# Attention on one core: the maxima of the second lot transposed at step 4, the products with M and the key transposes one step sooner, and the normalising spread over two steps

## The diff under test

The transposes of the second lot of maxima go from step 0 to the end of step 4. The products with M (and the copy of their result to h0) go from steps 1 and 2 to steps 0 and 1, the key transposes from steps 3 and 4 to steps 2 and 3. On VectorE the statistics follow one step sooner, and the second half of the normalising comes one step after the first half instead of right behind it. One product for a maximum, which goes with the products with M, moves from step 2 to step 0. The load of the maxima stands behind the store of h0 and the next load of x. The waits for bank 7 follow the new order. No operation is added or taken away.

```diff
-LATE_MAX_AT = 0
-H0_AT = (1, 2)
-KEYS_AT = (3, 4)
+LATE_MAX_AT = 4
+H0_AT = (0, 1)
+KEYS_AT = (2, 3)
 NORM_AT = (5, 6)
@@ SyncE, sequence
-                load_max(b, par, 1)
                 if front:
                     store_h0(b + 2)
                 if ahead:
                     load_x(b + 3)
+                load_max(b, par, 1)
@@ VectorE, sequence
                                 normalise(b + 2, 0)
+                            if s == H0_AT[1] + 2 and front:
                                 normalise(b + 2, 1)
@@ TensorE, sequence
-                    if s == LATE_MAX_AT and main:
-                        if first:
-                            pe.wait_ge(a_m, 2 * b + 1)
-                        else:
-                            pe.wait_ge(v_nm, 3 * b - 1)
-                        max_transpose(b, 1)
                     if s in H0_AT and front:
                         i = H0_AT.index(s)
                         if i == 1:
                             pe.wait_ge(a_h0, 2 * (b + 2) + 1)
+                        elif first and main:
+                            pe.wait_ge(a_m, 2 * b + 1)
                         elif main:
-                            pe.wait_ge(a_m, 2 * b + 2)
+                            pe.wait_ge(v_nm, 3 * b - 1)
                         h0_tiles(b + 2, i, 0)
                         max_products(3)
                         h0_tiles(b + 2, i, 1)
@@
                         elif front:
                             pe.wait_ge(a_h0, 2 * (b + 2) + 2)
                         else:
-                            pe.wait_ge(a_m, 2 * b + 2)
+                            pe.wait_ge(v_nm, 3 * b - 1)
                         k_transpose(b + 1, KEYS_AT.index(s))
                     if s in NORM_AT and front:
-                        if s == NORM_AT[0]:
+                        if s == NORM_AT[0] and main:
+                            pe.wait_ge(a_m, 2 * b + 2)
+                        elif s == NORM_AT[0]:
                             pe.wait_ge(a_kt, 2 * (b + 1) + 2)
                         else:
                             wait_apart(pe, v_zl, 2 * (b + 2) + 1, passed)
                         z_transpose(b + 2, NORM_AT.index(s))
+                    if s == LATE_MAX_AT and main:
+                        if not last:
+                            pe.wait_ge(a_kt, 2 * (b + 1) + 2)
+                        else:
+                            pe.wait_ge(v_nm, 3 * b - 1)
+                        max_transpose(b, 1)
@@
                     if s == LAST_SUMS_AT and not first:
                         if front:
                             pe.wait_ge(a_x, 3 * (b + 2) + 1)
-                        elif not last:
-                            pe.wait_ge(a_kt, 2 * (b + 1) + 2)
                         else:
                             pe.wait_ge(a_m, 2 * b + 2)
                         o_transpose(b - 1, 2)
```

## The computation

```python
h = tok(x, ...)                                # 16 x 512 x 192
h = h + attn(layernorm(h), w_qkv, w_out)
h = h + ffn(layernorm(h), ...)

def attn(x, w_qkv, w_out):                     # scale = 192 ** -0.5
    q, k, v = jnp.split(x @ w_qkv, 3, axis=2)  # v is not used
    attn_score = jnp.einsum('binh,bjnh->bijn', q, k) * scale
    attn_weight = jax.nn.softmax(attn_score, axis=2)
    out = jnp.einsum('bijn,bjnh->binh', attn_weight, k)
    return out.reshape(B, S, W) @ w_out
```

## Where the time went without the edit

| what | value |
|---|---|
| time before, median of 3 | 1281.4 us (1280.87 to 1281.66) |
| profiled execution: time, span | 1280.39 us, 1278.7 us |
| granted TensorE clock over the span | 0.961 |
| TensorE matmuls busy (PE) | 1143.1 us, 89% |
| VectorE busy (DVE) | 902.6 us, 71% |
| ScalarE busy (ACT) | 721.9 us, 56% |
| GpSimd busy (POOL) | 402.5 us, 31% |

### Profiler output for the unedited kernel

How to read it: one execution, slowest core, us unless ns; L and a number is a source line. 1 busy time by engine, 2 the same in 40 slices (tenths; PEclk the granted TensorE clock), 3 DMA queues, 4 the chain that set the end, 5 groups by cost and what they waited for, 6 DMA issues and landing times.

```text
span 1278.7 us, 21429 instructions
## 1 busy us (share of the span) xinstructions
PE 1143.1 (89%) x6372; PEld 649.5 (51%) x6372; DVE 902.6 (71%) x2032; ACT 721.9 (56%) x991; POOL 402.5 (31%) x407
## 2 busy tenths in 40 slices
PE   1984679999999999999999999999998879999998
PEld 0883414334444444444444444444432359998898
DVE  4887587787787777877778787787774255666553
ACT  0761306666666666666666666666665655445552
POOL 7754351120120201202012021120201148767774
PEclk8998768999999999999999999999998979999999
DMA  6217450313334143251342314313212022222311
GB/s 186 78 53 233 103 146 26 118 45 125 95 72 122 53 105 103 70 124 53 95 111 62 124 62 86 117 57 113 83 43 82 13 87 75 74 74 79 98 57 37
DMA packets 95424, 113.12 MB, mean 88 GB/s; under 512 B 14289, under 2 KB 82608, under 8 KB 95376
## 3 DMA queue, kind: packets, MB, share of 16 engines
q1 hardware_dynamic: 91408, 103.08, 27.9%
q0 software_dynamic: 3968, 9.44, 2.7%
HBM read 66.07 MB, written 44.04 MB: 86 GB/s over the span
## 4 chain that ended last, share of the span: by engine, by line
PE 43%; issue 32%; DVE 9%; POOL 5%; ACT 2%; DMA 0%; POOLq 0%; DVEq 0%; SPq 0%; ACTq 0%
PE ps L1428 8%; PE ps L1119 7%; PE ps L1438 6%; PE ps L1088 6%; PE ps L1072 4%; PE ps L1106 4%; POOL part L776 3%; PE ps L1440 3%; DVE mx L962 3%; POOL rstd L764 2%; DVE part L958 1%; PE ps L1063 1%; PE ps L636 1%; PE ps L1140 1%; DVE zc L952 1%
## 5 line engine op out<-in xcount | busy, mean ns | idle before, releaser
L962 DVE TENSOR_REDUCE mx<-ps 128x1 f32<-128x512 f32 x768 | 515.8, 689 | 157.6 <-PE ps L1088 152.1
L861 ACT ACTIVATE wide<-ps 128x1024 f32<-128x1024 f32 x384 | 380.3, 1023 | 60.4 <-PE ps L1106 58.8
L1119 PE MATMUL ps<-wide,kaug 128*32 128x512 f32 x1536 | 204.4, 608 | 1.1 <-ACT wide L861 1.1
L1088 PE MATMUL ps<-k_even,q_even 96*128 96x512 bf16 x384 | 154.6, 405 | 11.5 <-DVE mx L962 10.4
L1088 PE MATMUL ps<-wide 96*128 96x512 bf16 x384 | 148.1, 387 | 8.5 <-DVE mx L962 7.1
L764 POOL TENSOR_TENSOR rstd<-ve,half 128x2 f32<-128x2 f32 x32 | 24.8, 776 | 365.1 <-DVE ve L937 365.1
L772 POOL TENSOR_TENSOR rest<-x,part 128x512 f32<-128x512 f32 x48 | 55.7, 1161 | 241.6 <-ACT part L836 241.6
L1327 POOL TENSOR_TENSOR act_lo<-wide,act_hi 128x512 fp32r<-128x512 f32 x96 | 121.9, 1302 | 4.4 <-ACT act_hi L1361 4.4
L1428 PE MATMUL ps<-zc,w0c 128*128 128x512 f32 x480 | 121.2, 405 | 2.0 <-DVE zc L650 2.0
L1358 ACT ACTIVATE wide<-ps,b 128x512 f32<-128x512 f32 x96 | 66.8, 696 | 99.1 <-PE ps L1428 99.1
L1106 PE MATMUL ps<-wide 98*128 98x512 bf16 x384 | 114.4, 381 | 2.9 <-ACT wide L861 2.9
(11 more groups left out here) (149 smaller groups left out, 1599.3 us busy)
## 6 DMA issues: line engine op xcount, KB each, us to landing
parts_d<-part SPq DMA_DIRECT2D x48, 384.0 KB, 2.6
wide<-parts_d SPq DMA_DIRECT2D x288, 64.0 KB, 2.5
q_even<-parts_d SPq DMA_DIRECT2D x144, 64.0 KB, 2.9
k_even<-parts_d SPq DMA_DIRECT2D x144, 64.0 KB, 3.0
h_d<-h SPq DMA_DIRECT2D x16, 384.0 KB, 2.4
y_d<-z_or_y SPq DMA_DIRECT2D x16, 384.0 KB, 2.8
lnxb<-lnx_d SPq DMA_DIRECT2D x15, 383.2 KB, 3.9
lnx_d<-wide POOLq DMA_DIRECT2D x8, 384.0 KB, 11.0
```

The source lines that it names most:

```text
L861: act.activation(E[:, u % 2, s % 4, :, :], ps[:, 2 * (s % 2):2 * (s % 2) + 2, :], ACT.Exp, scale=SCALE).then_inc(a_exp, 1)
L962: dve.tensor_reduce(mx[:, k % NT, k // NT:k // NT + 1], ps[:, 4 + k % 2, :], AX_X, ALU.max, negate=True).then_inc(v_mx, 1)
L1088: pe.matmul(ps[:, 4 + k % 2, :], qs[par][0:ST, h, t * P:(t + 1) * P], ks[par][0:ST, h, :], start=True, stop=True).then_inc(t_mx, 1)
L1119: last = pe.matmul(ps[32 * j:32 * j + 32, 6, :], kaug[par][:, t, 4 * (u // 2) + j, :], E[:, u % 2, j, i, :], start=(t == 0), stop=(t == NT ...
```

## Forecast, written ahead of the run

The prediction took TensorE to set the pace in attention. Waits of 2.15 us less 1.1 us given back leave about 1.0 us a sequence, 14 us over 14 full sequences: 1267 us, range 1257 to 1280 us.

## On the chip

Change in run time: -2.5%.

The kernel after takes 1249.88 us (median of 4, 1247.66 to 1250.97) against 1281.53 us (median of 4, 1280.87 to 1281.78) on the same chip: ratio 0.9752, 95% interval 0.9735 to 0.9768. It is 31.65 us faster.

A forecast was written before the change was run, and what follows sets the result against it.

The forecast's parts named there:

- That TensorE sets the pace and these two waits lengthen the sequence: In attention, TensorE is busy at nine tenths; its waits at steps 0 and 5 cost 0.95 and 1.2 us a sequence.
- I put the give-back at 0.7 us a sequence: Bank 7's four short steps in a row: hand-overs cost 0.7 us a sequence, and VectorE another 0.4 us.
- The hand-overs that the forecast named: In bank 7, transposes wait for the key copy, those of z for the maxima copy; 0.35 us or so each.
- The gross gain: TensorE's waits at steps 0 and 5 both go, 2.15 us a sequence before anything is given back.
- With a little from the last two: The last two sequences add only a little to the 14 us of the 14 full sequences.
- The strongest way to the other side: Steps 2 to 5: gapless ScalarE sets step length, four hand-overs cost 0.5 us more each; about 1295 us, chance of slower 0.10.

## Review

### Why the prediction was right in direction and wrong in size

**The main cause.** Two waits of TensorE that a sequence had and no longer has make up about 27 of the 31.65 us. In steady state it waited 0.63 to 0.72 us at step 0 for VectorE to split the last maxima and 0.93 us at step 5 for the normalising, 1.60 us together, and the period became 1.59 us shorter, 20.6 us over 13 periods. The first of the two was 4.24 us long once, between sequences 14 and 15, and that stretch became 6.35 us shorter. Moving only the transposes of the maxima to another step (step 12) made a period 0.64 us shorter and the kernel 17.5 us faster; in the profiled execution the 13 periods gave 8.4 us and that one stretch 4.7 us. Putting VectorE's statistics and normalising back to their old steps in the kernel after made a period 1.05 us longer and the kernel 14 us slower.

**That TensorE sets the pace and these two waits lengthen the sequence: right.** With both waits gone the period is shorter by nearly their sum.

**"I put the give-back at 0.7 us a sequence": wrong, it is the step that failed for the body of the kernel.** The forecast took 0.95 and 1.2 us as the gain and set 1.1 us against them: 0.7 us for hand-overs of bank 7 (a piece of work that waits until the piece before it has been copied out of the bank) and 0.4 us for VectorE. Measured, the net give-back was next to none: 1.60 us of waits gone, 1.59 us of time gone. The hand-overs that the forecast named did come, at half their price. The transposes of the maxima wait 0.21 or 0.28 us for the key copy and those of z 0.17 us at most for the copy of the maxima, about 0.33 us a sequence. As much was saved elsewhere. The number of hand-overs is the same before and after, and the kernel before paid 0.3 us for one that the kernel after gets for nothing, that between its two pieces with M:

```profile
513.53 0.38 PE L1088 MATMUL ps<-wide 96*128 96x512 bf16 x1
...
513.97 0.62 PEld L1052 LDWEIGHTS ps<-M,lnxb 96*128 96x128 f32 x4 [0.56 <-ACT h L819]
...
514.73 0.38 PE L1088 MATMUL ps<-wide 96*128 96x512 bf16 x1
```

With that wait in between, the two products for maxima start 1.20 us apart; the same two start 0.88 us apart in the kernel after (552.53 and 553.41 us), where weighted sums lie between the two pieces with M and give ScalarE the time for the copy. The forecast charged the new hand-overs and did not credit the old one. It also took its price of 0.35 us from a weight load (PEld) that stood idle ahead of the second key transposes. A weight load can stand idle while the matmuls before it still run, so its wait isn't TensorE's: that step was 1.17 us long from score to score, no longer than in the kernel after (1.24 us). VectorE gave nothing back: the waits for maxima are 17.7 us (44 times) against 17.5 us (44 times) before. One reason is the maximum between the halves of the normalising: with both halves in a row again, a product for a maximum waited 0.4 us once a sequence and the kernel was about 5 us slower.

**The gross gain: too high as a steady figure, for the wrong reason.** The mean of 0.95 us for the first wait holds one of 4.24 us (at the last boundary) and one of 1.41 us, and the mean of 1.2 us holds one of 5.16 us ahead of the first sequence, which the change can't touch. The steady waits were 0.67 and 0.93 us, 1.60 us where the forecast had 2.15 us. So the forecast spread single events over all sequences and left out what they were.

**"With a little from the last two" sequences: wrong, this is the other half of the miss.** The stretch with the single wait of 4.24 us became 6.35 us shorter. At that boundary between sequences 14 and 15, and only there, GpSimd works on the weights of the feed-forward part while VectorE splits, and VectorE's cast and subtraction take 1.06 and 2.59 us instead of 0.17 us. With GpSimd's work held back until the split was done, and nothing else changed but the DMA of these weights that follows it, they took 0.17 us, the wait fell to 0.94 us and the kernel before went from 1280.62 to 1275.52 us. That DMA is not the reason: the slow cast ran with none beside it, and ordinary splits take 0.17 us an operation beside a DMA share of 0.64. The granted clock fell to its lower level (0.50, 1.2 GHz) during that wait and stood there until 982 us; with GpSimd held back it stayed at 1.00 over 975 to 982 us; by the durations of the matmuls behind the wait that is 2.2 us of the 5.4 us gained there. The change doesn't make the split quick, it moves its reader four steps away. The Trainium skill, page "SBUF — State Buffer", section "SBUF: two separate sides", says that GpSimd shares one SBUF port pair with VectorE as an exclusive lock, against a VectorE operation in a two-port mode or, where GpSimd reads SBUF, one with two SBUF inputs: whichever starts first holds the pair for its whole instruction, and the other is blocked. The trace agrees for the subtraction, which has two SBUF inputs: it started 0.07 us behind the GpSimd subtraction beside it and ended at 977.63 us, 0.04 us behind it. The cast ended at 974.92 us, 0.03 us behind GpSimd's cast; in which mode it ran, no run shows.

**The strongest way to the other side: its condition came, its cost did not.** The forecast feared that ScalarE would run without a gap in steps 2 to 5 and set their length, at 0.5 us more for each of four hand-overs. ScalarE is indeed busy for the whole of 554.5 to 561.4 us. But the scores of steps 2 to 6 start at 554.27, 555.50, 556.74, 558.19 and 559.61 us, 1.2 to 1.45 us a step, and the new waits are the 0.33 us above and not 2 us more. In the kernel before these four steps took 2.5, 1.3, 1.2 and 2.2 us; the first of them held the second piece with M, the last the wait for the normalising.

**What stays open.** 2.7 us of the gain lie in the last stretch of attention, which has the same instructions in both kernels. Its matmuls ran at the lower clock in the profile of before (0.79 and 0.69 in windows of 7 and 6 us ahead of the feed-forward part) and at 1.00 after. With GpSimd held back it was low again (0.73 and 0.75), so the lost wait is not the reason; with the normalising together it was 1.00. When the clock falls there was not controlled, and executions of one kernel differ by 3 to 6 us, so this part may be chance. So may be some of the 2.4 us ahead of sequence 0.

### What to carry to other kernels

Read waits one by one before taking their mean: one outlier among sixteen (4.24 us among 0.7 us) was another mechanism, with a gain of its own and a clock penalty behind it. When pieces that share a buffer are put in another order, price the hand-overs of both orders and charge only the difference. Take the price from the start times of the matmuls, not from the idle time of a weight load: one of 0.56 us cost 0.3 us here, and one of 0.35 us no time that shows. Where one engine serves another's short steps, let it come back between two pieces of a long job: one maximum between two halves of a 1.46 us job was worth 0.25 us a period.

### What the runs showed of the hardware

- A cast of 16 elements per partition took 1.06 us and a subtraction with two operands in SBUF 2.59 to 2.62 us on VectorE while GpSimd ran a cast of 1.14 us and a subtraction of 2.62 to 2.65 us, against 0.17 us each with GpSimd held back. Between them the cast from bf16 back to float, also from SBUF, kept its 0.17 us; it had started 0.02 us ahead of GpSimd's subtraction. Whether that or its kind spared it, no run shows.
- In the last sequence, where TensorE has no products for maxima and waits for exponentials, the granted clock can fall without a long wait. With only the transposes of the maxima moved, TensorE's longest wait there was 0.68 us, and yet 16 matmuls of the weighted sums took 3.57 us (1.92 us elsewhere), with a mean granted clock of 0.83 over 968 to 978 us, and of 0.50, the lower level, from 972 to 974 us:

```profile
970.67 0.60 PE L1107 MATMUL ps<-wide 98*128 98x512 bf16 x2 [0.31 <-ACT wide L862]
971.20 3.57 PE L1120 MATMUL ps<-wide,kaug 128*32 128x512 f32 x16
```
